# Starts of the moving operands in SBUF: 2 KB multiples instead of 960 bytes past one

### Which function is being tuned?

```python
xn = _layernorm(x)                                   # x: 8192 tokens x 512, fp32
# minLSTM with a gate: fast and slow halves, 256 columns each
z  = sigmoid(xn @ W_z + b_z);  ht = xn @ W_h + b_h
h  = parallel_scan(1.0 - z, z * ht)                  # h[s] = (1-z[s]) h[s-1] + z[s] ht[s]
attn = sigmoid(h @ W_g + b_g) * h
# shared FFN, hidden size 256, and 8 routed experts
out_shared = square(relu(xn @ Ws1)) @ Ws2
prob = trunc(softmax(top-2 of xn @ Wr))              # 0 unless a weight is exactly 1
out_routed = sum over experts e of prob[e] * (square(relu(xn @ W1[e])) @ W2[e])
return x + attn + out_shared + out_routed
```

### What was edited?

A tensor of 1,920 bytes per partition, which nothing reads or writes, is placed behind the weights, and the six moving operands are placed behind it. The weights take 65,536 bytes and so end 128 bytes past a multiple of 2 KB; the padding ends at a multiple of 2 KB, and each moving operand is 8 KB or 4 KB long. Before, the moving operands stood between other tiles and started 960 bytes past a multiple of 2 KB. The staging tiles `wz_in` and `w2_in` also come to multiples of 2 KB, and other tiles start 128 bytes lower modulo 2 KB than before. The instructions are the same.

```diff
         w1_hi, w1_lo = sb("w1_hi", [P, K, F], F32R), sb("w1_lo", [P, K, F], F32R)
         w2_hi, w2_lo = sb("w2_hi", [P, KF, D], F32R), sb("w2_lo", [P, KF, D], F32R)
+        row_start = sb("row_start", [P, (2048 - 128) // 4])
+        xT_hi, xT_lo = sb("xT_hi", [P, K, TOK], F32R), sb("xT_lo", [P, K, TOK], F32R)
+        h_hi, h_lo = sb("h_hi", [P, K, TOK], F32R), sb("h_lo", [P, K, TOK], F32R)
+        hidT_hi, hidT_lo = sb("hidT_hi", [P, KF, TOK], F32R), sb("hidT_lo", [P, KF, TOK], F32R)
         wz_in, w2_in = sb("wz_in", [P, K, D])[:, :, :], sb("w2_in", [P, KF, D])[:, :, :]
         wr_in = sb("wr_in", [P, K, NE])
 
@@
         mean_rstd_all = sb("mean_rstd_all", [P, NB, 2])
-        xT_hi, xT_lo = sb("xT_hi", [P, K, TOK], F32R), sb("xT_lo", [P, K, TOK], F32R)
         z = sb("z", [P, 2, TOK])
         a = sb("a", [P, 2, TOK])
         zh = sb("zh", [P, 2, TOK])
         h = sb("h", [P, K, TOK])
-        h_hi, h_lo = sb("h_hi", [P, K, TOK], F32R), sb("h_lo", [P, K, TOK], F32R)
         gate = sb("gate", [P, K, TOK])
         relu = sb("relu", [P, KF, TOK])
         hid = sb("hid", [P, KF, TOK])
-        hidT_hi, hidT_lo = sb("hidT_hi", [P, KF, TOK], F32R), sb("hidT_lo", [P, KF, TOK], F32R)
         y = sb("y", [P, G, P])
```

### What does the profiler show before the change?

The page is one execution under the profiler, slowest core; times in us unless marked ns, Lnnn a source line. Parts: engine busy times, 40 slices in busy tenths (PEclk is TensorE's granted clock), DMA queues, the critical chain, the costliest instruction groups (busy, mean ns, idle before and its releaser), DMA issues.

```text
span 725.7 us, 9909 instructions
## 1 busy us (share of the span) xinstructions
PE 715.2 (99%) x3176; PEld 588.4 (81%) x3176; DVE 532.1 (73%) x895; ACT 241.0 (33%) x403; POOL 24.2 (3%) x38
## 2 busy tenths in 40 slices
PE   9999999999999999999999999999999999999995
PEld 8788888888888888888888888888888888888884
DVE  5898676776768668677786767767686786777666
ACT  3543323323233332423333233233333324234230
POOL 4000000000000000000000000000000000000000
PEclk9999999999999999999999999999999999999998
DMA  8825315253341634406253251533416254160502
GB/s 259 181 84 117 116 30 132 72 123 108 64 109 58 137 94 100 117 24 145 77 116 116 39 131 61 126 105 74 103 54 142 89 110 118 21 141 14 117 1 59
DMA packets 115136, 70.49 MB, mean 97 GB/s; under 512 B 7345, under 2 KB 106161, under 8 KB 115121
## 3 DMA queue, kind: packets, MB, share of 16 engines
q1 hardware_dynamic: 112432, 68.20, 38.6%
q10 hardware_dynamic: 2528, 2.10, 0.9%
q0 software_dynamic: 160, 0.01, 0.0%
HBM read 37.77 MB, written 16.78 MB: 75 GB/s over the span
## 4 chain that ended last, share of the span: by engine, by line
PE 95%; DVE 1%; issue 0%; DVEq 0%
PE pj L786 95%; DVE stats L452 0%; DVE h L581 0%; DVE yT L660 0%; PE tp L786 0%; DVE yT L649 0%; DVE wz_lo L513 0%; DVE y L664 0%; DVE mean_rstd L462 0%; PE tp L842 0%; DVE var_eps L464 0%; DVEq L174 0%; DVE y L652 0%; DVEq L663 0%
## 5 line engine op out<-in xcount | busy, mean ns | idle before, releaser
L568 DVE SCALAR_TENSOR_TENSOR zh<-pj,bias,z 128x512 f32<-128x512 f32 x64 | 48.0, 750 | 108.7 <-PE pj L786 96.6
L392 ACT ACTIVATE z<-pj,bias 128x512 f32<-128x512 f32 x64 | 44.0, 688 | 239.4 <-PE pj L786 237.0
L786 PE MATMUL pj<-xT_lo,wz_hi 128*128 128x512 f32 (+1 forms) x260 | 101.5, 390 | 0.0
L786 PE MATMUL pj<-xT_lo,wh_hi 128*128 128x512 f32 (+1 forms) x260 | 101.5, 390 | 0.0
L786 PE MATMUL pj<-xT_hi,wz_lo 128*128 128x512 f32 (+1 forms) x260 | 101.0, 388 | 0.0
L786 PE MATMUL pj<-xT_hi,wh_lo 128*128 128x512 f32 (+1 forms) x260 | 101.0, 388 | 0.0
L786 PE MATMUL pj<-h_lo,wg_hi 128*128 128x512 f32 x256 | 100.8, 394 | 0.0
L786 PE MATMUL pj<-xT_hi,wz_hi 128*128 128x512 f32 (+1 forms) x260 | 100.2, 386 | 0.3 <-DVE wz_lo L513 0.3
L786 PE MATMUL pj<-h_hi,wg_lo 128*128 128x512 f32 x256 | 100.3, 392 | 0.0
L786 PE MATMUL pj<-xT_hi,wh_hi 128*128 128x512 f32 (+1 forms) x260 | 100.1, 385 | 0.0
L786 PE MATMUL pj<-h_hi,wg_hi 128*128 128x512 f32 x256 | 99.5, 389 | 0.0
(11 more groups left out here) (94 smaller groups left out, 1120.0 us busy)
## 6 DMA issues: line engine op xcount, KB each, us to landing
x_q<-in_L_attn_x_dram SPq DMA_DIRECT2D x64, 256.0 KB, 4.9
x_tok<-in_L_attn_x_dram SPq DMA_DIRECT2D x15, 1024.0 KB, 5.3
xn_q<-x_tok SPq DMA_DIRECT2D x240, 64.0 KB, 2.1
out_dram<-y SPq DMA_DIRECT2D x60, 256.0 KB, 4.1
gate<-in_L_attn_W_g_dram SPq DMA_DIRECT2D x4, 256.0 KB, 8.2
x_tok<-in_L_attn_x_dram SPq DMA_DIRECT2D x2, 256.0 KB, 3.9
x_tok<-in_L_attn_x_dram ACTq DMA_DIRECT2D x2, 256.0 KB, 4.2
hid<-in_L_ffn_Ws_dram SPq DMA_DIRECT2D x4, 128.0 KB, 5.8
```

Source lines behind the costliest of these rows:

```text
L392: act.activation(z[:, c % 2, :], u[:, :], ACT.Sigmoid, bias=bias[:, c:c + 1]).then_inc(z_a_ready, 1)
L568: dve.scalar_tensor_tensor(zh[:, c % 2, :], pj_bank(Z_H + 2 * c + 1)[:, :], bias[:, K + c:K + c + 1], z[:, c % 2, :], ALU.add, ALU.mult).t ...
L786: mm = pe.matmul(dst, st, mv, start=(i == 0 and j == 0), stop=end)
```

### What were the times without the change?

| | before |
|---|---|
| time, median of 3 runs | 727.69 us (727.66 to 727.71) |
| the profiled execution's own time | 727.45 us |
| its span | 725.7 us |
| mean granted TensorE clock | 0.997 of full speed |
| TensorE matmul busy | 715.2 us (99%) |
| TensorE weight load busy | 588.4 us (81%) |
| VectorE busy | 532.1 us (73%) |
| ScalarE busy | 241.0 us (33%) |

### What was predicted before the run?

The prediction took TensorE to bound the kernel: 3042 products of 512 columns at 229.2 ns, 697.3 us of the chain, with 15.7 ns each in hand. It expected no change from the new starts: 727.4 us, within 718 to 729.

### Faster or slower?

Change in run time: +1.5%.

The changed kernel takes 738.12 us (median of four; 738.03 to 741.19) against 727.69 us before. The ratio is 1.0154 with a 95% interval of 1.0128 to 1.0180, so it is slower by about a per cent and a half; the medians differ by 10.4 us, a ratio of 1.0143; one of the four executions, the one of 741.19 us, lifts the other figure. The profiled execution took 738.03 us, with a span of 736.2 us.

What follows compares the result with a forecast made beforehand.

Steps and rivals of the forecast that it cites:

- what bounds the kernel: Whole kernel: TensorE, busy 715.2 of 725.7 us; the end is set by 3042 times the pace of one 512-column product.
- that the pace doesn't hang on where the operands start: 512-column products: pace the same for all moving operands and weight blocks, so likeliest no effect of the start, 727.4 us.
- The other evidence against the start: 256-column products: 113.3 ns at the head, 118.2 ns at the tail, equal starts modulo 256, so something besides the address counts.
- The rival for slower: 512-column products: operand rows meet other streams' rows more often, one more nanosecond a product, 730.7 us; chance of slower 0.12.
- The size for faster: 512-column products: the start costs 2.5 ns, by which two 256-column head products beat one; about 720 us; chance of faster 0.35.

### Why was the prediction wrong?

The forecast was 727.4 us, most likely no difference, within 718 to 729 us; measured were 738.12 us.

**Right: what bounds the kernel.** The time was said to be 3042 times the pace of one 512-column product, with nothing of VectorE, ScalarE or the DMAs on the path. It is: the pace rose from 228.89 to 232.38 ns, 3.49 ns times 3042 are 10.6 us where 10.4 were measured, and VectorE and ScalarE have the same busy time as before within 0.2 us. With the moving operands alone put back to 960 bytes past a multiple of 2 KB, the kernel took 727.76 us; with all other tiles alone put back, it took 738.31 us. So the other tiles' shift of 128 bytes is no part of it.

**Wrong: that the pace doesn't hang on where the operands start.** This was the step that failed: the forecast put the effect of the new start on the pace at nothing, and it was +3.49 ns a product, 10.4 us in all. The nothing was argued from the pace being the same for x, h and hidden operands and for every block of weights. But blocks of weights differ by 512 bytes, hi and lo tiles by 4 or 8 KB, and all the moving operands had one start modulo 2 KB. The distance (start of the weights minus start of the moving operand) was the same modulo 256 bytes in every product of the kernel before. The trace held no variation of what the change varies, so its evenness was no evidence.

The main cause is that distance. A weight load of 0.19 us runs beside each product, and products start 0.23 us apart, so both operands are being read for most of the time. The change left the weights 128 bytes past a multiple of 256 and moved the other stream from 192 bytes past one to 0; the distance went from 192 to 128, and 128 is the slowest of the three that were measured: 192 gave 228.89 ns and 727.7 us, 128 gave 232.38 ns and 738.1 to 738.3 us, 0 gave 226.67 ns and 721.1 to 721.3 us. The absolute place of the moving operands is not what costs: with weights and moving operands both moved by 1,088 bytes, so that the moving ones stood on multiples of 2 KB and the distance was that of before, the kernel took 727.71 us and had its old pattern of gaps; with the padding ahead of the weights, so that both began on multiples of 2 KB, it took 721.33 us; with both 128 bytes past one, 721.22 us. Nor is it the place of the weights alone: 128 bytes past a multiple of 2 KB they were in kernels of 727.7, 738.1 and 721.2 us.

With the distance of 128 the weight loads show it too: one in seven is recorded with 192 ns instead of 187 or 188, 362 between 100 and 690 us, and each of them runs beside one of the 362 products that are followed by a gap of 240 or 241 ns. At the distances 192 and 0 there is no such load in that stretch and no such gap.

The Trainium skill (page "SBUF — State Buffer", section "Who interferes with whom") gives TensorE two SBUF read ports, one for the moving operand and one for weight loads, and calls them independent. The runs agree in so far as loads and products do overlap. They differ where it would follow that the place of one doesn't matter to the other: between 226.67 and 232.38 ns a product is 2.5%, by the distance of the two starts alone. The measurement decides.

**The other evidence against the start.** The forecast also took it that 256-column products had two paces, 113.3 and 118.2 ns, at equal starts. That reading stands, and two more kernels bear it out: with the moving operands alone put back, and with both operands moved by 1,088 bytes, the distance was 192 as before, yet the head took 117.8 ns and the tail 113.3, the other way round. So something beside the distance counts for that width. But that something else counts too didn't show that the address doesn't.

**The rival for slower.** "Operand rows that now start where other streams' rows start meet them more often" was priced at 1 ns a product, 730.7 us, and slower had a chance of 0.12. That sum starts from the measured 727.7 us and not from the forecast's 727.4, and its end lies outside the forecast's own range of 718 to 729 us, which so had no room for the rival. The cost was 3.49 ns, three and a half times the price. The forecast had itself counted 15.7 ns a product over a floor of 213.3 ns (one column a cycle at 2.4 GHz) that could depend on the start, and gave 1 ns of it to this rival without a row for the size. Nor was it a meeting of equal starts: those are the fastest of the distances measured.

**The size for faster.** If the start cost the 2.5 ns by which two half-width products beat a full one, about 720 us were forecast. A layout with distance 0 does come to 721.2 us, 2.2 ns a product less than before, but the reason given isn't it: at distance 0 the half-width products of the first tile take 120.0 ns each, more than the 113.3 ns of before. That the forecast's 720 us and the 721.2 us lie so close is luck.

**Open.** That the weight reads and the moving reads hold each other up is inferred from the dependence on the distance, from their overlap and, at distance 128, from the longer loads beside the long gaps. A load is longer by only 4 to 5 ns there and the gap by some 10; the products weren't run without weight loads, and no view shows a stall of a read itself. Remainders other than 0, 128 and 192 weren't tried, nor 128 and 192 with an odd multiple of 256 bytes added, nor float32r operands of other widths than 512 and 256 columns. Where the 13.3 ns come from that even the best layout takes over 213.3 ns, 226.67 being 17/16 of it, wasn't tried either.

### What carries over to other kernels?

- Where TensorE is busy without a pause and its products still start further apart than one granted clock cycle a column (here by 6 to 9%), compare the starts of stationary and moving operands with each other, not with a round number: here equal starts modulo 256 bytes gave 721.2 us, and 128 bytes between them 738.1. Aligning only one of the two can make it worse.
- Any small tensor put ahead of large ones shifts the distance unseen. Fix it by the order of the tiles and a padding, and read the pace from the distance between starts mid-kernel, over a whole number of repeats of its pattern.
- A pace that is even over all products proves nothing about an address that all of them share modulo the step that counts.

### What did the runs show of the hardware?

- The pace of back-to-back 512-column float32r products, each with its own weight load, at a granted clock of 1.00, kept to repeating patterns: gaps of 225 to 228 ns at distance 0; 226, 229 and 232, within 1 ns, at 192; at 128 six gaps of 228 to 233 and one of 240 or 241. From 100 to 690 us seven gaps in a row at distance 128 always summed to 1626 or 1627 ns, and three at 192 to 686 or 687, while VectorE, ScalarE and the DMAs worked beside them.
- The order of the distances isn't the same for 256 columns: the last 24 of them in the first tile took 113.3 ns each before the change (192), 118.6 after it (128), and 120.0 with distance 0. And the two other layouts with distance 192 took 117.7 and 117.8 ns in that stretch, where the kernel before had slipped from 118.0 to 113.3 ns behind one longer gap. So for that width something beside the distance decides as well; that it is the phase in which the stream happens to start fits these rows, but isn't shown. The slip in the kernel before, on TensorE's timeline:

```profile
13.81 0.28 PE L786 MATMUL pj<-xT_hi,wz_lo 128*128 128x256 f32 x1
13.93 0.28 PE L786 MATMUL pj<-xT_lo,wz_hi 128*128 128x256 f32 x1
14.05 0.39 PE L786 MATMUL pj<-xT_hi,wh_hi 128*128 128x256 f32 x1
14.28 0.28 PE L786 MATMUL pj<-xT_hi,wh_lo 128*128 128x256 f32 x1
14.39 0.28 PE L786 MATMUL pj<-xT_lo,wh_hi 128*128 128x256 f32 x1
```

From the one at 14.05 us to the next start are 223 ns and not some 118; ahead of it the starts are 117 to 122 ns apart, behind it 113 or 114 ns.

- The Trainium skill (page "TensorE: Matmul & The Clock Gate", section "Back-to-back issue gap") says that the spacing in such a stream is set by the weight load and the matmul together. The runs agree in so far as the start of the weights alone changed it, from 232.38 to 226.67 ns. The section gives about 131 ns for a sustained stream of 512 columns, and 518 cycles for an isolated gap; that is 216 ns at 2.4 GHz. The best here was 226.67 ns, 544 cycles, above both, and the measurement decides.
